# Audio tower, one core: VectorE's feed-forward sum and row normalisation moved within the step

**Trace summary.** One profiled execution on the slowest core, in us unless ns is written; L12 is line 12 of the kernel. 1 busy time (PEld: TensorE's weight loads), 2 busy tenths in 40 slices (PEclk: granted clock), 3 DMA queues, 4 the chain that ended last, 5 costly groups with the idle time before them and its releaser, 6 DMA issues.

```text
span 1173.1 us, 22258 instructions
## 1 busy us (share of the span) xinstructions
PE 1073.6 (92%) x8920; PEld 996.4 (85%) x8920; DVE 640.9 (55%) x1311; ACT 625.9 (53%) x1303; POOL 299.9 (26%) x353
## 2 busy tenths in 40 slices
PE   4877798889888898879999999999999999999997
PEld 4867688889888888768989999999999999999997
DVE  2546666677667677666667432324546555434433
ACT  3455665576665665557666455444444444444443
POOL 3455544355443553243212001100000000000000
PEclk8989999899999999989999999999999999999999
DMA  5201110011110100403101121131121120112311
GB/s 170 72 18 72 36 36 30 7 36 37 36 36 2 36 19 19 143 1 108 37 19 36 36 70 36 35 116 61 36 70 36 35 70 35 54 53 62 96 53 35
DMA packets 29370, 58.50 MB, mean 50 GB/s; under 512 B 3410, under 2 KB 19540, under 8 KB 28244
## 3 DMA queue, kind: packets, MB, share of 16 engines
q1 hardware_dynamic: 29268, 57.09, 15.1%
HBM read 44.89 MB, written 12.19 MB: 49 GB/s over the span
## 4 chain that ended last, share of the span: by engine, by line
PE 75%; DVE 10%; POOL 6%; issue 4%; ACT 4%; DMA 0%; SPq 0%; DVEq 0%; ACTq 0%; POOLq 0%
PE psum L985 23%; PE psum L987 22%; PE psum L986 22%; PE psum L1162 1%; PE psum L1094 1%; DVE row_max L900 1%; DVE fh_lo L795 1%; DVE xn L963 1%; PE psum L1131 1%; PE psum L1173 1%; POOL h_rstd L533 1%; DVE resid L806 1%; ACT fh_hi L618 1%; PE psum L1123 1%; POOL x_lo L470 1%
## 5 line engine op out<-in xcount | busy, mean ns | idle before, releaser
L795 DVE TENSOR_TENSOR fh_lo<-psum,fh_hi 128x496 fp32r<-128x496 f32 x256 | 172.4, 673 | 346.5 <-ACT fh_hi L618 346.3
L985 PE MATMUL psum<-we_hi,fh_hi 128*128 128x256 f32 x1024 | 293.1, 286 | 36.1 <-DVE resid L806 31.2
L986 PE MATMUL psum<-we_lo,fh_hi 128*128 128x256 f32 x1024 | 291.0, 284 | 0.0
L987 PE MATMUL psum<-we_hi,fh_lo 128*128 128x256 f32 x1024 | 291.0, 284 | 0.0
L614 ACT ACTIVATE psum<-psum,b1T 128x496 f32<-128x496 f32 x168 | 108.9, 648 | 244.7 <-PE psum L987 244.7
L985 PEld LDWEIGHTS psum<-we_hi,fh_hi 128*128 128x128 f32 x1024 | 196.3, 192 | 46.7 <-issue 33.9
L985 PE MATMUL psum<-x_hi,we_hi 128*128 128x248 f32 (+1 forms) x688 | 231.3, 336 | 0.2 <-DVE fh_lo L795 0.2
L986 PE MATMUL psum<-x_lo,we_hi 128*128 128x248 f32 (+1 forms) x688 | 228.6, 332 | 0.0
L987 PE MATMUL psum<-x_hi,we_lo 128*128 128x248 f32 (+1 forms) x688 | 228.1, 332 | 0.0
L986 PEld LDWEIGHTS psum<-we_lo,fh_hi 128*128 128x128 f32 x1024 | 196.5, 192 | 6.0
L987 PEld LDWEIGHTS psum<-we_hi,fh_lo 128*128 128x128 f32 x1024 | 197.0, 192 | 0.0
(11 more groups left out here) (141 smaller groups left out, 1848.4 us busy)
## 6 DMA issues: line engine op xcount, KB each, us to landing
x_hi<-x_spill SPq DMA_DIRECT2D x21, 496.0 KB, 3.5
x_lo<-x_spill SPq DMA_DIRECT2D x21, 496.0 KB, 4.5
x_raw<-in_xT_dram SPq DMA_DIRECT2D x16, 496.0 KB, 3.5
we_raw<-in_w_dram SPq DMA_DIRECT2D x6, 1024.0 KB, 7.4
x_spill<-x_hi SPq DMA_DIRECT2D x16, 248.0 KB, 2.5
x_spill<-x_lo SPq DMA_DIRECT2D x16, 248.0 KB, 2.7
out_dram<-resid SPq DMA_DIRECT2D x16, 192.0 KB
resid<-in_w_dram SPq DMA_DIRECT2D x2, 1024.0 KB, 6.8
```

Source lines behind the costliest of these rows:

```text
L795: nc.vector.tensor_tensor(fh_lo[:, i % SLOTS, :, 0:S], ps_f_clips(i), fh_hi[:, i % SLOTS, :, 0:S].bitcast(F32), ALU.subtract).then_inc(f_l ...
L985: nc.tensor.matmul(dst, lhs_hi, rhs_hi, start=first, stop=False)
L986: nc.tensor.matmul(dst, lhs_hi, rhs_lo, start=False, stop=False)
L987: return nc.tensor.matmul(dst, lhs_lo, rhs_hi, start=False, stop=last)
```

**Timings so far.**

- time, median of 3 runs: 1177.32 us (1174.68 to 1177.58)
- the profiled execution's own time: 1175.32 us
- its span in the profile: 1173.1 us
- TensorE (PE) matmuls busy: 1073.6 us, 92%
- VectorE (DVE) busy: 640.9 us, 55%
- ScalarE (ACT) busy: 625.9 us, 53%
- GpSimd (POOL) busy: 299.9 us, 26%
- chain that ended last: PE 75%, DVE 10%, POOL 6%, issue 4%, ACT 4%
- TensorE's granted clock, mean: 0.972 of full speed

**Reference program.**

```
h = LayerNorm(tanh(pair @ Wd^T + bd) @ Wp^T + bp) * gamma + beta        # token front end
h = h + attention(norm(h))       # 16 heads of 16; k and v through a latent of 64; decay on scores; softmax; Wo
x = norm(h)                      # then four experts, 256 -> 1024 -> 256
y_e = relu(x @ W1[e] + b1[e]) @ W2[e] + b2[e]
u = sigmoid(x @ Wu + bu);  k = clip(ceil(4 u), 1, 4)
out = h + sum over i = 1..4 of (u / i if k >= i else 0) * y_[(s + i - 1) mod 4]
```

**Patch.** In VectorE's step, the sum `add_output` of even steps goes ahead of the centring and of `ffn_lo(ua)`; the statistics of the next pair's rows go from behind `ffn_lo(uc)` to right behind the softmax's shift, and the normalised rows `xn` from the end of the step to behind the reciprocal of the row sums. The scaling of the heads (`oT`) becomes a function, `scale_heads`; up to step 7 (`FAST`) it is called ahead of the shift, and later at its old place. In GpSimd's step, the two small operations of that normalisation (`h0_ve`, `h0_rstd`) go from behind `hidden_lo(turned[2])` to right behind `oT_lo`.

```diff
@@ GpSimd, step
                 if tile_in(n5):
                     pool.wait_ge(oT_hi_ok, n5 + 1)
                     nc.gpsimd.tensor_tensor(oT_lo[:, :, :], oT[:, :, :], oT_hi[:, :, :].bitcast(F32), ALU.subtract).then_inc(oT_lo_ok, 1)
+                p = norm_pair(s)
+                if p is not None:
+                    pool.wait_ge(h0_mv_ok, 2 * p + 2)
+                    nc.gpsimd.tensor_tensor(h0_ve[:, :], h0_mv[:, :, 1], eps[:, :], ALU.add).then_inc(h0_ve_ok, 1)
+                    pool.wait_ge(h0_ve_ok, p + 1)
+                    nc.gpsimd.tensor_tensor(h0_rstd[:, :], h0_ve[:, :], neg_half[:, :], ALU.pow).then_inc(h0_rstd_ok, 1)
                 hidden_lo(turned[1])
...
                 hidden_lo(turned[2])
-                p = norm_pair(s)
-                if p is not None:
-                    (the same four lines)
                 hidden_lo(turned[3])
@@ VectorE
+            def scale_heads(n):
+                if not tile_in(n):
+                    return
+                dve.wait_ge(pv_sum, n + 1)
+                dve.wait_ge(inv_T_ok, n + 1)
+                after(dve, oT_lo_ok, n)
+                nc.vector.tensor_tensor(oT[:, :, :], ps_oT, inv_T[:, :, :], ALU.mult).then_inc(oT_ok, 1)
+
@@ VectorE, step
+                if s < DENSE and s % 2 == 0 and s >= 10:
+                    add_output((s - 10) // 2)
                 y_center(y0)
                 ffn_lo(ua)
...
                 y_scale(y1)
+                if s <= FAST:
+                    scale_heads(n5)
                 if tile_in(n4):
                     (the shift: probs - row_max)
+                p = norm_pair(s)
+                if p is not None:
+                    dve.wait_ge(h0_ok, 2 * p + 2)
+                    for j in range(2):
+                        nc.vector.bn_stats(h0_stats[:, j, :], tile_rows(2 * p + j)).then_inc(h0_st_ok, 1)
+                    for j in range(2):
+                        dve.wait_ge(h0_st_ok, 2 * p + j + 1)
+                        nc.vector.bn_aggr(h0_mv[:, j, :], h0_stats[:, j, :]).then_inc(h0_mv_ok, 1)
                 ffn_lo(ub)
-                if s < DENSE and s % 2 == 0 and s >= 10:
-                    add_output((s - 10) // 2)
-                if tile_in(n5):
-                    (the scaling of the heads, as in scale_heads)
+                if s > FAST:
+                    scale_heads(n5)
                 if tile_in(n4):
                     (row_sum and row_inv)
+                if p is not None:
+                    dve.wait_ge(h0_rstd_ok, p + 1)
+                    after(dve, xn_turned, p)
+                    for j in range(2):
+                        nc.vector.tensor_scalar(xn[:, j, :], tile_rows(2 * p + j), h0_mv[:, j, 0:1], h0_rstd[:, j:j + 1],
+                                                ALU.subtract, ALU.mult).then_inc(xn_ok, 1)
                 if s >= DENSE:
                     add_output(unit(ua)[0])
...
                 ffn_lo(uc)
                 if gate_pair(s) is not None:
                     gate_weights(gate_pair(s))
-                p = norm_pair(s)
-                if p is not None:
-                    (the statistics, as above)
                 ffn_lo(ud)
-                if p is not None:
-                    (the normalised rows, as above)
```

More of the change, by code:

```diff
@@ L905, in step @@
                                             ALU.subtract).then_inc(shift_ok, 1)
-                ffn_lo(ub)
-                if s < DENSE and s % 2 == 0 and s >= 10:
-                    add_output((s - 10) // 2)
-                if tile_in(n5):
[L910 to L913, removed]
+                p = norm_pair(s)
[6 more added lines that the diff above has]
+                        nc.vector.bn_aggr(h0_mv[:, j, :], h0_stats[:, j, :]).then_inc(h0_mv_ok, 1)
+                ffn_lo(ub)
+                if s > FAST:
+                    scale_heads(n5)
                 if tile_in(n4):
@@ L949, in step @@
                     gate_weights(gate_pair(s))
-                p = norm_pair(s)
-                if p is not None:
[L952 to L957, removed]
-                ffn_lo(ud)
-                if p is not None:
[L960 to L964, removed]
+                ffn_lo(ud)
             split_wd(0)
```

**Estimate beforehand.** While attention and the first expert interleave, TensorE has the most work but stops where VectorE is late. Gains of 29 + 15 + 5 less 8 make 41 us, so 1177.3 - 41 = 1136 us, range 1118 to 1160.

**After the run.** Faster: a run takes 3.5% less time than it did.

The changed kernel takes 1135.41 us (median; 1133.47 to 1136.28) against 1176.12 us for the kernel before, timed beside it: a ratio of 0.9652, with a 95% interval of 0.9632 to 0.9671, or 41 us less. The profiled execution has a span of 1133.0 us.

What follows compares the result with a forecast made beforehand.

Steps and rivals of the forecast that it cites:

- the sum: Even steps: TensorE's second feed-forward layer waits 31.2 us in 10 stops for VectorE's sum into `resid`; 29 us expected back.
- the normalised rows: TensorE's transposes wait 20.5 us in 14 stops for `xn`; moving it to the odd step's middle was counted as 15 us.
- the clock: While attention and first expert interleave, fewer stops should lift TensorE's granted clock, 0.972 over the span; 5 us, an estimate.
- the price: Odd steps: statistics ahead of `oT` make it 0.7 us later and the output projection waits; 8 us over twelve steps.
- The way to the other side: Odd steps: VectorE, held for GpSimd's reciprocal root, delays attention residual and centring over 5 us each; about 1190 us; slower 0.05.

**Why the forecast was right, and which terms were not.**

The forecast was 1136 us (1118 to 1160), by 29 us from the sum, 15 from the normalised rows and 5 from the clock, less 8 for a later `oT`. The measured 1135.41 us fits to the microsecond, and the direction and the main cause were right. That the fit is so close is luck: the sum and the clock gave more than was counted for them, the normalised rows far less, the price was nearly nothing, and these errors cancel.

**The main cause: TensorE no longer waits for the feed-forward's sum.** Before, TensorE stopped in each even step until VectorE, done with the softmax's row maximum and shift, had added the pair's output and so freed the PSUM bank: 31.2 us in 10 stops. The sum's input was ready and VectorE was idle for 1.53 us at an earlier place; 0.87 us of sum fitted there. With this one move alone the kernel took 1137.44 us, 38 us less (ratio 0.9657, 0.9629 to 0.9686). That is nearly the whole gain of 41 us, and above the 34 us that the prediction gave to sum and clock together. In steps 10 to 30, where the sum was moved, TensorE's time without a matmul fell by 26.4 us, near the 29 us counted, and its matmuls took 12.6 us less.

**The clock was right in direction, and too small.** In steps 10 to 26 of the kernel before the granted clock was 0.96; in the stretch behind a stop of 2.94 us it was seen at 0.50 (1.2 GHz). After the change it is 1.00 there, and the same matmuls take 249.39 us instead of 258.89 us: 9.5 us in this stage, against 5 us forecast. With the sum alone it is 8.6 us (250.26 us). Over the run matmul busy time fell by 8.2 us (1073.6 to 1065.4), since steps 4 to 10 went the other way, and by 13.8 us with the sum alone (to 1059.8).

**The step that failed is the normalised rows: 15 us were counted, and alone they are worth nothing measurable.** The prediction counted the wait for the rows (20.5 us in 14 stops) as time on the path and took off a quarter. With the normalisation moved alone the kernel took 1176.59 us against 1175.38 us (ratio 0.9997, 0.9981 to 1.0013). Three quarters of these stops' time lay outside steps 10 to 26 (15.3 us of 20.5), and there other waits mostly took their place. By stages, with the normalisation alone moved:

- Ahead of step 4, 2.5 us were gained; but with the sum alone moved, which changes nothing there, it was 1.8 us.
- In steps 4 to 10 the 6.8 us of stops for the rows were gone, but the waits for the low part of `oT`, for the front end's tanh output and for its input's low part grew by 6.1 us together (8.7 to 11.1, 1.8 to 4.0 and 0 to 1.5). With slower matmuls the stage took 0.9 us more (114.26 to 115.11). With all of the change the time without a matmul was 23.2 us there, against 22.1 us before.
- In steps 10 to 26 the stops for the rows were 5.2 us, and that much less time without a matmul did come (5.0 us). But with the stop for the sum still there, every even step now lost clock, and the matmuls took 1.7 us longer: 3.3 us were left.
- In steps 26 to 30, 5.2 us were lost (83.36 against 78.16 us). In step 28 a stop of 3.42 us for the rows and one of 3.36 us for the sum became one of 7.69 us for the sum, so the time moved to the next wait. In the trace the sum comes behind the softmax, whose product with the decay stands behind GpSimd's split of the next expert's weights. The other 3.7 us are slower matmuls, and that the move causes these is not shown.

On top of the sum's move the normalisation gives more in the middle: 251.82 us for steps 10 to 26 with both, 257.65 us with the sum alone, so 5.8 us. Of that, the whole run shows 2 us (1137.44 to 1135.41 us), within the spread of either; in the two traces steps 4 to 10 take it back (120.86 us with both, 114.55 us with the sum alone).

**The price was too high.** The prediction charged 8 us, 0.7 us in each odd step, because the normalisation's statistics now stand ahead of the scaled heads `oT`, for which the output projection waits. They do stand there; but TensorE has no stop at all in the odd steps from 11 to 23, so it is still busy with other matmuls when `oT` comes. These steps went from 16.6 to 16.72 us, 0.1 us each. With the statistics put behind `oT` the kernel took 1132.78 us (1130.40 to 1134.47), and its odd steps 16.6 us. What did appear at the output projection is about 0.29 us in each *even* step, where the sum's stop had hidden it: with the sum alone moved it is 0.28 us already, so it belongs to the sum's move and not to the statistics.

**The way to the other side did not come.** The prediction's strongest way to a slower kernel (about 1190 us) had VectorE held in the middle of each odd step until GpSimd has the reciprocal root, with over 5 us of delay. VectorE does stand there, for 0.86 us, but no stop of TensorE grows out of it in these steps.

**What stays open** is steps 4 to 10. They took 114.3 us before, 114.6 with the sum alone, 115.1 with the normalisation alone, 115.0 with both but the scaling of the heads at its old place, 117.8 with both and the normalisation moved in the middle only, and 120.9 with the whole change. TensorE's clock goes with it: 0.93, 0.93, 0.91, 0.91, 0.88 and 0.87, while its time without a matmul stays between 21.1 and 23.2 us. So the stage is longer mainly by slower matmuls. The early scaling of the heads looks dear by 5.8 us, but with it put back the whole kernel gained just 1.6 us (1133.78 us), inside the spread. And with the normalisation moved in the middle only, steps 4 to 7 took 61.78 us against 58.36 us before, by the clock alone, with nothing changed in them. So why the clock is lower there is not shown.

**What to carry to other kernels.**

Of two stops that an engine makes in each pass, take first the long one whose input is ready and for which the late engine has an idle hole earlier in its queue: it can be moved at little cost (here 0.28 us a pass at the next wait), and a long stop of TensorE can also cost clock behind it. Ask where a row of waits lies before it is counted: of 20.5 us of short stops only 5.2 us lay in the steady passes. There they were worth 3.3 us while the stop of 2.94 us stood, and 5.8 us once that was gone. Elsewhere price a stop by what would end the next wait, not by its own length: 6.8 us of stops gone in one stage came back as 6.1 us at other waits. And add up a forecast by stages, since what is saved in one can be given back in another.

**What the runs showed of the hardware.**

The same stop of 2.94 us left TensorE at the full clock in some even steps (15.10 us of matmul time, clock 1.00) and brought it to half in others (17.55 us, clock 0.84 over the step). So a regular stop made steps of two lengths, 18.7 us (three of eight) and 20 to 21 us (five of eight), out of equal work. With the normalisation alone moved a stop of 2.95 us is the only one left in these steps, and all eight came out alike, 19.1 to 19.2 us at a clock of 0.91. Stops of 0.28 and 0.65 us in each even step, with the sum alone moved, left the clock at 1.00.

The same instructions with the same stops can run at another clock elsewhere: two kernels that differ in no step after 7 took 70.58 and 75.15 us for steps 26 to 30, with 13.7 us without a matmul in both and clocks of 0.95 and 0.89.
